# A chunk's statistics by themselves, loads on two queues, and GpSimd's fills in other places

## The diff under test

- Statistics, power and shift are computed for the first chunk alone, and then for the other three together; `var1_ready`, `pow1_done` and `shift_ready` count the two parts. The power for `rstd`, used by the residual, moves to the first residual item, in attention.
- Only Wqkv and the first layer norm's two vectors are loaded on ScalarE's queue. The other weights follow x, the RoPE table and bqkv on SyncE's queue, and are waited for ahead of attention.
- ScalarE applies an Identity to one column before it waits for its loads.
- GpSimd's pass that adds the values' bias is gone; the bias is a per-partition bias of ScalarE's copy of the transposed heads' output (item O).
- GpSimd fills k, q and v of chunks 0 and 1 ahead of attention; those of chunks 2 and 3 stand in the list at steps -3 to 7, and the fills of k and q for the second group no earlier than step 10.
- GpSimd's constant fills stand in another order, around the two powers.

```diff
--- before.py
+++ after.py
@@ -63,6 +63,7 @@
...
 SPARE = 41
+LATER = 10
 ORDER = [(0, 1, 2, 3)] * NG
@@ -178,10 +179,12 @@
...
         for c in range(NS):
-            put(where["K", (g - 1, c)] + 1, "k", g, c)
-            put(where["R", (g - 1, c)] + 1, "q", g, c)
+            put(max(where["K", (g - 1, c)] + 1, LATER + 2 * c), "k", g, c)
+            put(max(where["R", (g - 1, c)] + 1, LATER + 2 * c + 1), "q", g, c)
             put(value_end[g - 1, c], "v", g, c)
             assert where["Q", (g, c)] > where["R", (g - 1, c)] + 1
+    for p, kind, c in ((-3, "q", 2), (-1, "k", 2), (2, "v", 2), (3, "q", 3), (6, "k", 3), (7, "v", 3)):
+        put(p, kind, 0, c)
     for n in range(4 * NS):
@@ -300,7 +303,9 @@
...
         wr_sb = sb("wr_sb", [P, E])
-        bqkv_bc = sb("bqkv_bc", [P, 3 * D])
+        bqkv_bc = sb("bqkv_bc", [P, 2 * D])
+        bv_col = sb("bv_col", [P, 1])
+        touched = sb("touched", [P, 1])
         bo_bc = sb("bo_bc", [P, D])
@@ -475,9 +481,17 @@
...
             sp.dma_start(rope_sb[:], rope.rearrange("(t p) k f -> p t k f", p=P)).then_inc(ld_c, 16)
-            sp.dma_start(bqkv_bc[:], bqkv.rearrange("(o n) -> o n", o=1).to_broadcast([P, 3 * D])).then_inc(ld_c, 16)
-            sp.dma_start(bo_bc[:], bo.rearrange("(o n) -> o n", o=1).to_broadcast([P, D])).then_inc(ld_c, 16)
-            sp.dma_start(b2_bc[:], b2.rearrange("(o n) -> o n", o=1).to_broadcast([P, D])).then_inc(ld_c, 16)
+            sp.dma_start(bqkv_bc[:], bqkv[0:2 * D].rearrange("(o n) -> o n", o=1).to_broadcast([P, 2 * D])).then_inc(ld_c, 16)
+            sp.dma_start(bv_col[:], bqkv[2 * D:3 * D].rearrange("(p o) -> p o", o=1)).then_inc(ld_w, 16)
+            for n, v in ((2, ln2_g), (3, ln2_b)):
+                sp.dma_start(ln_col[:, n:n + 1], v.rearrange("(p o) -> p o", o=1)).then_inc(ld_w, 16)
+            sp.dma_start(wo_sb[:], Wo).then_inc(ld_w, 16)
+            sp.dma_start(w1_sb[:], W1).then_inc(ld_w, 16)
+            sp.dma_start(w2_sb[:], W2.rearrange("(c p) d -> p c d", p=P)).then_inc(ld_w, 16)
+            sp.dma_start(b1_col[:], b1.rearrange("(c p) -> p c", p=P), allow_slow_non_contiguous=True).then_inc(ld_w, 16)
+            sp.dma_start(wr_sb[:], Wr).then_inc(ld_w, 16)
+            sp.dma_start(bo_bc[:], bo.rearrange("(o n) -> o n", o=1).to_broadcast([P, D])).then_inc(ld_b, 16)
+            sp.dma_start(b2_bc[:], b2.rearrange("(o n) -> o n", o=1).to_broadcast([P, D])).then_inc(ld_b, 16)
             sp.wait_ge(attn_done, NG * NS + 1)
@@ -513,13 +527,17 @@
...
                                pattern=[[-1, P]], channel_multiplier=1).then_inc(consts, 1)
+            pool.memset(kg[:, :, :, MROW:MROW + PARTS], 1.0).then_inc(consts, 1)
+            pool.memset(vg[:, :, :, HD:HD + 1], 1.0).then_inc(consts, 1)
+            pool.memset(kg[:, :, :, MROW + PARTS:HALF], 0.0).then_inc(consts, 1)
+            pool.memset(qg[:, :, :, MROW:HALF], 0.0).then_inc(consts, 1)
+            pool.wait_ge(var1_ready, 1)
+            pool.tensor_tensor(rstd1[:, 0:SUP], var1[:, 0:SUP], mhalf[:, 0:SUP], ALU.pow).then_inc(pow1_done, 1)
             pool.iota(iota[:], [[1, E]], base=0, channel_multiplier=0,
                       allow_small_or_imprecise_dtypes=True).then_inc(consts, 1)
-            pool.memset(qg[:, :, :, MROW:HALF], 0.0).then_inc(consts, 1)
-            pool.memset(kg[:, :, :, MROW:MROW + PARTS], 1.0).then_inc(consts, 1)
-            pool.memset(kg[:, :, :, MROW + PARTS:HALF], 0.0).then_inc(consts, 1)
-            pool.memset(vg[:, :, :, HD:HD + 1], 1.0).then_inc(consts, 1)
             pool.memset(vg[:, :, :, HD + 1:R], 0.0).then_inc(consts, 1)
+            pool.wait_ge(var1_ready, 2)
+            pool.tensor_tensor(rstd1[:, SUP:T], var1[:, SUP:T], mhalf[:, SUP:T], ALU.pow).then_inc(pow1_done, 1)
             for half in range(2):
@@ -529,10 +547,6 @@
...
             pool.tensor_copy(identh[:], ident[:]).then_inc(consts, 1)
-            pool.wait_ge(var_ready, 1)
-            pool.tensor_tensor(rstd1[:], var1[:], mhalf[:], ALU.pow).then_inc(pow_done, 1)
-            pool.tensor_tensor(rstd[:], var[:], mhalf[:], ALU.pow).then_inc(pow_done, 1)
             def power(s, first):
@@ -588,6 +602,12 @@
...
                     pool.wait_ge(x0_ready, NS * (n - 1) + c + 1)
+                elif c == 0:
+                    pool.wait_ge(ld_b, 16 * 2)
+                    pool.wait_ge(var_ready, 1)
+                    pool.tensor_tensor(rstd[:], var[:], mhalf[:], ALU.pow).then_inc(pow_done, 2)
+                if n == 1:
+                    pool.wait_ge(pow_done, 2)
                 if n == 3:
@@ -601,7 +621,10 @@
...
                     if kind in "kqv":
-                        if kind == "v":
+                        if args[0] == 0:
+                            pool.wait_ge(rotated, args[1] + 1)
+                            pool.wait_ge(v_read, args[1] * 2 + 4)
+                        elif kind == "v":
                             pool.wait_ge(pv_done, n["X"] + 1)
@@ -629,16 +652,12 @@
...
             pool.wait_ge(consts, 16)
-            pool.wait_ge(ld_c, 16 * 4)
-            for c in range(NS):
-                t4 = slice(c * SUP, (c + 1) * SUP)
-                values = v_all[:, t4, :, :].rearrange("p t h d -> p t (h d)")
+            for c in range(2):
+                pool.wait_ge(rotated, c + 1)
+                for kind in "kq":
+                    filled(kind, 0, c)
                 pool.wait_ge(v_read, c * 2 + 4)
-                pool.tensor_tensor(values, values, bqkv_bc[:, 2 * D:3 * D].unsqueeze(1).to_broadcast([P, SUP, D]), ALU.add).then_inc(v_ready, 1)
-                pool.wait_ge(v_ready, c + 1)
-                pool.wait_ge(rotated, c + 1)
-                for kind in "kqv":
-                    filled(kind, 0, c)
+                filled("v", 0, c)
             attention()
@@ -708,15 +727,12 @@
...
                 act.sem_inc(c, 1)
-            act.dma_start(wqkv_sb[:], Wqkv).then_inc(ld_w, 16)
-            for n, v in enumerate((ln1_g, ln1_b, ln2_g, ln2_b)):
-                act.dma_start(ln_col[:, n:n + 1], v.rearrange("(p o) -> p o", o=1)).then_inc(ld_w, 16)
-            act.dma_start(wo_sb[:], Wo).then_inc(ld_w, 16)
-            act.dma_start(w1_sb[:], W1).then_inc(ld_w, 16)
-            act.dma_start(w2_sb[:], W2.rearrange("(c p) d -> p c d", p=P)).then_inc(ld_w, 16)
-            act.dma_start(b1_col[:], b1.rearrange("(c p) -> p c", p=P), allow_slow_non_contiguous=True).then_inc(ld_w, 16)
-            act.dma_start(wr_sb[:], Wr).then_inc(ld_w, 16)
-            act.wait_ge(ld_w, 16 * 10)
+            act.dma_start(wqkv_sb[:], Wqkv).then_inc(ld_q, 16)
+            for n, v in enumerate((ln1_g, ln1_b)):
+                act.dma_start(ln_col[:, n:n + 1], v.rearrange("(p o) -> p o", o=1)).then_inc(ld_q, 16)
+            act.wait_ge(consts, 1)
+            act.activation(touched[:], mhalf[:, 0:1], ACT.Identity)
+            act.wait_ge(ld_q, 16 * 3)
             act.wait_ge(shift_ready, 1)
@@ -741,10 +757,12 @@
...
                 gained(s)
+                act.wait_ge(shift_ready, 2)
                 normed(s + 1)
...
             values(NS - 1)
+            act.wait_ge(ld_w, 16 * 8)
             for (kind, args), n in tally():
@@ -758,7 +776,7 @@
...
                         act.wait_ge(a_proj, n["O"] - 1)
-                    act.activation(dT[:], spot((kind, args)), ACT.Copy).then_inc(at_free, 1)
+                    act.activation(dT[:], spot((kind, args)), ACT.Identity, bias=bv_col[:, 0:1]).then_inc(at_free, 1)
                 if kind in "KQR" :
@@ -863,20 +881,35 @@
...
                 last.then_inc(done, 1)
-            for t in range(T):
-                if t % SUP == 0:
-                    v.wait_ge(ld_x[t // SUP], 16)
-                v.bn_stats(stats[:, t, :], x_in[:, t, :]).then_inc(st_done, 1)
-            v.wait_ge(st_done, T)
+            def measured(c):
+                v.wait_ge(ld_x[c], 16)
+                for t in range(c * SUP, (c + 1) * SUP):
+                    v.bn_stats(stats[:, t, :], x_in[:, t, :]).then_inc(st_done, 1)
             step = Chain(dve, 0)
-            step(moments(step, slice(0, T), 0.0))
-            v.tensor_scalar(var1[:], var[:], 1.0 + EPS, EPS * EPS, ALU.mult, ALU.add)
-            v.tensor_scalar(var[:], var[:], 1.0, EPS, ALU.mult, ALU.add).then_inc(var_ready, 1)
-            v.wait_ge(pow_done, 1)
-            v.scalar_tensor_tensor(shift[:], mean[:], -1.0, rstd1[:], ALU.mult, ALU.mult).then_inc(shift_ready, 1)
-            v.wait_ge(ld_c, 16 * 4)
+            def varied(cols):
+                v.wait_ge(st_done, cols.stop)
+                step(moments(step, cols, 0.0))
+                v.tensor_scalar(var1[:, cols], var[:, cols], 1.0 + EPS, EPS * EPS, ALU.mult, ALU.add).then_inc(var1_ready, 1)
+                return v.tensor_scalar(var[:, cols], var[:, cols], 1.0, EPS, ALU.mult, ALU.add)
+            def shifted(cols, n):
+                v.wait_ge(pow1_done, n)
```

(23 more changed lines are left out.)

## The program it belongs to

```python
x = L0_attn_x                                   # (1, 2048, 128) float32
x = x + attn_layer(_layernorm(x))               # pre-norm attention, 16 heads of 8, RoPE, causal, then an MLP
x = x + moe_layer(_layernorm(x))                # 9 experts, top 2, hidden 352

# in attn_layer, on its own (already normalised) input:
normed = _layer_norm(x, ln1_g, ln1_b)
qkv = (normed @ Wqkv + bqkv).reshape(B, S, 3, H, hd)
q, k = rope(q), rope(k)
attn = softmax(where(causal, -inf, q @ k.T / sqrt(hd)))
x = x + (attn @ v) @ Wo + bo
h = _layer_norm(x, ln2_g, ln2_b)
x = x + gelu(h @ W1 + b1) @ W2 + b2
```

## Where the time went without the edit

| | before |
|---|---|
| median of 3 runs | 715.8 us (714.26 to 717.99) |
| the profiled execution | 717.98 us, span 716.2 us |
| TensorE busy | 581.2 us (81%) |
| VectorE busy | 522.3 us (73%) |
| ScalarE busy | 439.5 us (61%) |
| GpSimd busy | 300.1 us (42%) |
| chain that ended last | PE 57%, DVE 14%, ACT 10%, POOL 8%, issue 7%, DMA 3% |

### One profiled run, no edit

The page is one execution under the profiler, slowest core; times in us unless marked ns, Lnnn a source line. Parts: engine busy times, 40 slices in busy tenths (PEclk is TensorE's granted clock), DMA queues, the critical chain, the costliest instruction groups (busy, mean ns, idle before and its releaser), DMA issues.

```text
span 716.2 us, 13856 instructions
## 1 busy us (share of the span) xinstructions
PE 581.2 (81%) x4518; PEld 285.7 (40%) x4518; DVE 522.3 (73%) x1144; ACT 439.5 (61%) x914; POOL 300.1 (42%) x561
## 2 busy tenths in 40 slices
PE   0655988898999999999999989998799136999880
PEld 0431323233333244232343232332367126998770
DVE  2675878988979979979989889631267883676654
ACT  1431356769879889888988888888333104554442
POOL 6498123034256733242130211110376906777760
PEclk9975579999999999999999999999799557999995
DMA  5000000000000000000000000000332301111226
GB/s 127 0 1 1 1 0 1 1 2 2 1 1 2 1 2 2 1 2 1 1 1 2 1 1 1 1 1 1 92 90 61 90 1 41 46 49 48 49 40 176
DMA packets 23940, 16.93 MB, mean 24 GB/s; under 512 B 5711, under 2 KB 22578, under 8 KB 23872
## 3 DMA queue, kind: packets, MB, share of 16 engines
q1 hardware_dynamic: 16992, 9.49, 4.8%
q0 software_dynamic: 2560, 4.73, 2.6%
q10 hardware_dynamic: 4320, 1.84, 1.1%
HBM read 11.85 MB, written 4.72 MB: 23 GB/s over the span
## 4 chain that ended last, share of the span: by engine, by line
PE 57%; DVE 14%; ACT 10%; POOL 8%; issue 7%; DMA 3%; SPq 0%; DVEq 0%; POOLq 0%; ACTq 0%
PE ps L1133 17%; PE ps L1202 13%; ACT probs L776 8%; DVE mpart L922 6%; PE ps L1305 5%; PE ps L1173 4%; PE ps L1186 3%; PE ps L1189 2%; PE ps L1324 2%; PE ps L1235 2%; PE ps L1228 2%; DMA xg<-xn_rows,source 2%; PE ps L1169 1%; PE ps L1315 1%; POOL y_rows L694 1%
## 5 line engine op out<-in xcount | busy, mean ns | idle before, releaser
L922 DVE TENSOR_REDUCE mpart<-ps 128x1 f32<-128x512 f32 (+3 forms) x640 | 344.0, 604 | 59.9 <-PE ps L1191 31.8
L776 ACT ACTIVATE probs<-ps 128x512 f32<-128x512 f32 (+3 forms) x640 | 295.8, 548 | 67.3 <-PE ps L1202 66.2
L1202 PE MATMUL ps<-qmT,kz 64*128 64x512 bf16 (+3 forms) x640 | 181.1, 357 | 19.1 <-ACT probs L776 10.5
L1133 PE MATMUL ps<-probs,vg 128*32 128x512 f32 (+3 forms) x1280 | 152.7, 550 | 2.8 <-POOL probs L628 1.5
L1186 PE MATMUL ps<-kz,qT 64*128 64x512 bf16 x384 | 134.0, 401 | 4.6 <-DVE mpart L922 3.3
L1202 PEld LDWEIGHTS ps<-qmT,kz 64*128 64x128 bf16 x640 | 43.9, 94 | 181.4 <-ACT probs L776 143.1
L628 POOL TENSOR_SCALAR_AFFINE_SELECT probs<-probs 128x512 f32<-128x512 f32 x64 | 40.6, 634 | 171.1 <-ACT probs L776 171.1
L1189 PE MATMUL ps<-kz,qT 64*128 64x384 bf16 (+3 forms) x256 | 67.7, 323 | 3.2 <-DVE mpart L922 1.5
L1305 PE MATMUL ps<-wall_gu,xh 128*128 x160 | 50.8, 361 | 4.3 <-issue 4.1
L688 POOL DMA_INDIRECT xg<-xn_rows,source x40 | 40.9, 1023 | 30.2 <-DVE source L1049 18.2
L1190 PE MATMUL ps<-maskb,identb 64*128 64x128 bf16 x256 | 52.9, 229 | 0.0
(11 more groups left out here) (186 smaller groups left out, 879.3 us busy)
## 6 DMA issues: line engine op xcount, KB each, us to landing
wgu<-in_L_ffn_Wg SPq DMA_DIRECT2D x9, 176.0 KB, 2.3
wgu<-in_L_ffn_Wu SPq DMA_DIRECT2D x9, 176.0 KB, 2.5
wdn<-in_L_ffn_Wd SPq DMA_DIRECT2D x9, 128.0 KB, 2.4
x_in<-in_L_attn_x SPq DMA_DIRECT2D x4, 256.0 KB, 4.8
xn_rows<-xn SPq DMA_DIRECT2D x4, 256.0 KB, 3.3
x_in<-y_rows SPq DMA_DIRECT2D x4, 256.0 KB, 5.5
yk<-y_rows ACTq DMA_DIRECT2D x4, 256.0 KB, 6.1
out<-attn SPq DMA_DIRECT2D x4, 256.0 KB, 2.5
```

The costliest lines, as they stand in the source:

```text
L776: act.activation(probs[k % NPS][:, h, off:W], sT[(n["S"] - 1) % NB][:, 0:W - off], ACT.Exp, scale=SCALE).then_inc(exp_done, 1)
L922: v.tensor_reduce(out=mpart[j % 2][:, i, h, c:c + 1], in_=spot((kind, args))[:, 0:reading], axis=AX, op=ALU.max).then_inc(mx_free, 1)
L1133: last = pe.matmul(po[h * R:(h + 1) * R, off:W], vg[:, b, h, :], probs[k % NPS][:, h, off:W], start=(b == 0), stop=(b == SUP * (s + 1) - 1))
L1202: pe.matmul(sT[(n["S"] - 1) % NB][:, 0:W - off], kz[rows_of(h), g % 2, h // 2, b * P:(b + 1) * P], queries("R", (g, s))[rows_of(h), h // 2 ...
```

## On the chip

Run time went down by 2.5%.

The changed kernel takes 698.16 us (median of 4 runs, 696.5 to 702.15), the kernel before 715.7 us (4 runs, 714.26 to 717.99): a ratio of 0.9753 with a 95% interval of 0.9715 to 0.9792. The medians differ by 17.5 us; the interval stands for 14.9 to 20.4 us.

What follows compares the result with a forecast made beforehand. The prediction took a serial opening, bound by statistics and GpSimd's power, then GpSimd's fills, as the limit. It summed 715.8 - 16.9 (opening) + 1 (given back) - 2 (clock) to about 698 us, with 690 to 705 us 8 times in 10.

Steps and rivals of the forecast that it cites:

- The start: First chunk's statistics to ScalarE's normalising: shift at about 7.2 us, normalising from about 7.3 instead of 14.74 us, 7.4 us gained.
- The bias: GpSimd's chain before the first maxima: one pass of the values' bias goes, 1.24 us; maxima about 8.6 us sooner with the start.
- What ends the opening: Up to the first scores at 69.38 us: serial chain bound first by statistics and GpSimd's power, then by GpSimd's fills.
- The fills: Between first maxima and their use: the 8.3 us wait goes, 3.4 us to first scores stay, scores come at 52.5 us.
- Given back: First attention steps: fills of some 2 us each between masks and maxima, and a 2.9 us power at step 41, cost 1 us.
- The clock: Gap before attention's steps: clock at half level there may rise earlier without the gap, worth 0 to 6 us, taken as 2.
- The way to slower: First attention blocks: moved fills and power stall TensorE, clock stays half longer, over 20 us back, 721 us; slower by over 0.5%: 0.02.

## Afterwards

### Why the prediction was right in its sum, and where its steps missed

The cause of the 17.5 us is that the opening is one serial chain and the change shortens it in three places: the first exponentials start at 51.27 instead of 70.08 us, 18.8 us sooner. Each part alone brought them forward by 8.7 us (the start), 8.4 us (the moved fills) and 5.9 us (the bias), and the median by 8.1, 9.8 and 6.1 us. Together they bring less than their sum of 23 us, because they share time: two of the four passes of the bias lay among the fills that are moved anyway. Each of these differences also has about 1 us in it that is not the change's: in two other traces of the same opening work the first row maxima came 1.0 and 1.3 us sooner than in the trace of the kernel before.

- **The start** was forecast at 7.4 us, by a shift at 7.2 us and an early table load. ScalarE normalised from 7.25 us instead of 14.74 us. One piece was mis-sized: the power over 4 columns took 1.05 us and not a quarter of 2.94 us; over 12 it took 2.27 us, so there is a fixed part. The shift was there at 7.15 us even so, since the parts that were named, 3.71 + 0.87 + 1.4 + 0.74 us and 0.2 us for the shift, end at 6.9 us and left room for the missing 0.3 us. The forecast had no term for the loads: with all ten on one queue the last landed at about 11.1 us in the kernel before (issued at 6.5 us, 4.6 us to landing), and ScalarE waited for all of them. The early table load, the queues and the statistics were not run apart.
- **The bias** was the mis-sized term. The forecast counted one pass of 1.24 us, chunk 1's, and took chunk 0's to be hidden; with that, the first maxima were to end 8.6 us sooner. They ended 11.4 us sooner. With the bias alone put back on GpSimd in the changed kernel, the maxima and the exponentials came 2.5 us later, and the kernel took 702.0 us, a ratio of 0.980 to the kernel before. Chunk 0's pass was not hidden: it ran beside two RoPE products on VectorE, which took 2.36 us beside it and 1.29 us without it. The remaining 1.5 us is for the most part the late trace of the kernel before: against the two other traces of its opening the maxima came 10.1 and 10.4 us sooner, and 7.5 and 2.5 us make 10.0 us. In the late trace the granted clock was 0.53 from 48 to 52 us, in the two others 0.83 and 0.91, while the first scores were made.
- **What ends the opening** was taken to be GpSimd's fills throughout. That held before the change. Behind it VectorE goes from RoPE, ending at 39.36 us, straight into the maxima, with waits of 0.15 and 0.18 us in between. In the run with the fills back ahead of attention GpSimd was done with the two chunks' fills 4 us sooner than in the changed kernel, and the first row maxima came 0.9 us later. So by these two traces GpSimd's fills are no longer the only limit, and a still faster GpSimd would bring little here.
- **The fills** were forecast to remove the whole wait of 8.3 us between the end of the maxima and their use. That held: GpSimd's write began 0.3 us after the last maximum. The stay of 3.4 us from the write to the first scores was sized a little low; it took 4.0 us, because two scores for the next block's maxima, which had run inside the wait, now stand ahead of the turn on TensorE. With the fills alone put ahead of attention again in the changed kernel, the exponentials came 5.1 us later and the kernel took 703.1 us, a ratio of 0.981 to the kernel before.
- **Given back** was forecast at 1 us, by fills between masks and a 2.9 us power. Nothing was given back in the first blocks: the lead was 18.8 us at the first step and at the second block's maxima, and GpSimd still idled up to 14.65 us ahead of a mask. At the row maxima ahead of the power the lead was 20.9 us, behind it 21.1 us.
- **The clock** was forecast to bring 2 us, since TensorE no longer idles before the steps. The size is about right and the reason is not. The changed kernel won 2.5 us between its first exponentials and the third block's maxima. In eight traces that stretch took 45.7 us at a mean granted clock of 0.78, 47.2 us at 0.71, 48.2 to 48.3 us at 0.70 and 0.69, and 48.7 us at 0.67. By these rows the 2.5 us are the clock's: its half level ended at 71 us, 20 us into the stretch, instead of at 96 us, 26 us into it. But the changed kernel, which has no idle time ahead of its steps, also spent the first 20 us of them at half level. With that idle time of the kernel before partly filled with products of no use, the clock rose early, fell again by 68 us and rose near 95 us, and the kernel took 716.39 beside 716.42 us. With the fills alone moved, which removes the idle time as well, it rose at 71 us, fell at 75 us and rose again at 92 us. What decides its moment stays open.

The sum, 16.9 - 1 + 2 = 17.9 us, is close to the measured 17.5 us, and part of that is luck. By the traces the terms were 18.8 us, of which about 1 us is the late trace of the kernel before, nothing given back by the first three blocks, and 2.5 us for the clock. Later the lead fell by 0.8 us up to the end of attention and ended at 21.6 us. The traced execution was 2.3 us above the median for one kernel and 1.7 us below it for the other. The interval of the measured gain, 14.9 to 20.4 us, cannot tell terms of 1 and 2 us apart.

The way to slower, all moved work stalling TensorE in the first blocks, did not come about: GpSimd had time to spare there, as its idle 7.61 and 14.65 us ahead of masks and 3.84 us ahead of the second block's maxima show.

### What to carry to other kernels

When a steady stage stands behind a serial opening, look at what an engine does in program order ahead of the one result that the stage waits for; work whose result is used later can stand behind it, and the engine's idle time ahead of its next deadline says how much fits. An instruction that seems hidden on one engine is not free if it slows a neighbour that is on the path: compare the neighbour's durations with and without it. Parts that shorten the same wait don't add up, so size each with the others in place. And read an opening in more than one execution before a difference of 1 us in it is put down to an edit.

### What the runs showed of the hardware

- VectorE's product with both inputs in SBUF and GpSimd's addition disturb each other: 2.36 instead of 1.29 us for two products, 1.79 instead of 1.27 us for the addition. VectorE's maxima, read from PSUM, did not lengthen GpSimd's fills next to them (0.42 to 0.43 us for a subtraction). Beside RoPE single subtractions took up to 1.51 us: all fills of chunks 0 and 1 took 18.0 us in the changed kernel, those of one chunk 4.8 us behind RoPE in the kernel before. The Trainium skill, SBUF — State Buffer, Who interferes with whom, states that rule: "A DVE instruction with two SBUF inputs contends with a GpSimd instruction that reads SBUF". The traces agree with it.
- ScalarE's table load took 1.28 us, and the next activation started 0.01 us after it (2.71 + 1.28, and 4.00 us), as in the kernel before (13.45 + 1.28, and 14.74 us). The Trainium skill, ScalarE: Activation LUTs, What ACT_TABLE_LOAD costs, has about 1283 ns for the load, which agrees, and a drain of about 1380 ns with it, which does not show in these rows. It does not show either where an activation had just run: in the changed kernel one ended at 538.89 us and the next load started at 538.91 us.
- GpSimd's power took 1.05 us over 4 columns, 2.27 us over 12 and 2.94 us over 16: by the first and last some 0.42 us fixed and 0.16 us a column, worked out from these.
- A clock that had risen fell again soon: in the kernel before with 18 products put into the gap it was at 1.00 from 61 to 67 us and at 0.50 from 68 us. TensorE had stood idle for 2.80 us up to 66.48 us, and was busy for 2.41 of the 5 us from 65 to 70 us.
- The clock's price in attention's first steps: the same work took 45.66 us at a mean granted clock of 0.78 and 48.72 us at 0.67.
